# Flamingo-style gated block with routed experts: a reordered preamble, and pass one two half batches ahead

### What is the reference?

```python
def xattn(x, ctx):                       # heads of D = 8, scale 1/sqrt(D)
    q, k, v = heads(x@Wq+bq), heads(x@Wk+bk), heads(x@Wv+bv)
    y = softmax(causal(q k^T * scale)) v
    qc, kc, vc = heads(x@Wcq+bcq), heads(ctx@Wck+bck), heads(ctx@Wcv+bcv)
    y = y + softmax(qc kc^T * scale) vc
    return merge(y) @ Wp + bp

def ffn(x):                              # top-1 routing over E = 8 experts
    p = softmax(x @ Wr + br); idx = argmax(p); gate = max(p)
    xn = layernorm(x) * ln_g + ln_b
    return gate * (relu(xn @ W1[idx] + b1[idx]) @ W2[idx] + b2[idx])

x = x + tanh(g_xattn) * xattn(layernorm(x), ctx)
x = x + tanh(g_ffn) * ffn(layernorm(x))
```

### Which lines change?

The transposed and the normalised x get a buffer for each of the four chunks in place of two in turn, and the rests three in place of two. Values are projected a chunk later than the queries and keys and count on a semaphore of their own. The fills of key buffers 2 and 3 go from GpSimd to the end of ScalarE's preamble. The order of VectorE, ScalarE and TensorE in the preamble is rewritten, with eight matmuls whose result is not used at its start, and all pieces are made ahead of the first reduction. Pass one runs for two half batches ahead of the loop, and in the loop for 2b+2 and 2b+3. The transfers of the first half batch's shifts are issued ahead of the third batch's load. The core of the diff:

```diff
-        xh = part(2 * CT * C, 1)[0].rearrange("p (a i c) -> p a i c", a=2, i=CT)
-        xT = part(2 * CT * P, 1)[0].rearrange("p (a t) -> p a t", a=2)
+        xh = part(nchunk * CT * C, 1)[0].rearrange("p (a i c) -> p a i c", a=nchunk, i=CT)
+        xT = part(nchunk * CT * P, 1)[0].rearrange("p (a t) -> p a t", a=nchunk)
...
@@ sync
             load(1)
+            shifts(0, 0, 0)
             load(2)
-            shifts(0, 0, 0)
             shifts(1, 0, 1)
             load(3)
@@ gpsimd
+            rstd_of(0)
+            rstd_of(1)
+            pool.wait_ge(s_xh, 2)
+            pool.memset(Vz[:], 0.0).then_inc(s_vz, 1)
             pool.memset(Vcz[:], 0.0).then_inc(s_vz, 1)
-            pool.memset(Vz[:], 0.0).then_inc(s_vz, 1)
-            rstd_of(0)
...
+            for c in range(2, nchunk):
+                rstd_of(c)
             for c in range(1, nchunk):
-                rstd_of(c)
-            write_pieces(pool, 1)
-            fill_keys(pool, pool.tensor_copy, 2)
-            write_pieces(pool, 2)
-            fill_keys(pool, pool.tensor_copy, 3)
-            write_pieces(pool, 3)
+                write_pieces(pool, c)
@@ scalar
             xT_copy(0)
             act.wait_ge(s_wp, 2)
-            for c in range(nchunk):
+            for n in range(3):
+                first_piece(n)
+            act.wait_ge(s_ctxT, 1)
+            act.copy(ctxT, pb(7)[0:TC, :]).then_inc(s_ctxs, 1)
+            second_piece(0)
+            xT_copy(1)
+            second_piece(1)
+            first_piece(3)
+            second_piece(2)
+            for c in range(1, nchunk):
                 for j in range(3):
                     n = place_of(c, j)
                     first_piece(n)
-                    if n:
-                        second_piece(n - 1)
...
+                    second_piece(n - 1)
+                value_copy(c - 1)
+                if c < nchunk - 1:
+                    xT_copy(c + 1)
                 if c == 1:
+                    context_value_copy()
                     load_queries(act, 0)
             second_piece(3 * nchunk)
+            value_copy(nchunk - 1)
+            for slot in (2, 3):
+                fill_keys(act, act.copy, slot)
...
-                    if m and k in (3, 7) and 2 * b + 3 + k // 4 < 2 * B:
-                        maxima(2 * b + 3 + k // 4)
+                    if m and k in (3, 7):
+                        maxima(2 * b + 2 + k // 4)
...
-                    if m and k == 1:
-                        shift1(2 * b + 2)
+                    if cur and k == 1:
+                        shift1(2 * b + 1)
...
                     if m and k == 5:
-                        shift1(2 * b + 3)
+                        shift1(2 * b + 2)
...
             maxima(1)
-            shift1(1)
-            maxima(2)
@@ vector
-            rest_of(0)
-            for n in range(1, 4):
+            for n in range(3):
+                rest_of(n)
+            third_piece(0)
+            stats(2)
+            third_piece(1)
+            rest_of(3)
+            third_piece(2)
+            xhat(2)
+            rest_of(4)
+            third_piece(3)
+            rest_of(5)
+            third_piece(4)
+            stats(3)
+            rest_of(6)
+            third_piece(5)
+            xhat(3)
+            rest_of(7)
+            third_piece(6)
+            dve.wait_ge(s_bmm, 1)
+            dve.tensor_tensor(att_bias[:], pb(6)[:, 0:C], bp_bc, ALU.add).then_inc(s_abias, 1)
+            for n in range(8, 3 * nchunk + 1):
                 rest_of(n)
                 third_piece(n - 1)
...
+            third_piece(3 * nchunk)
...
-            for hf in range(3):
+            for hf in range(2):
                 for j in range(4):
                     reduce(hf, j)
                     if hf and j == 2:
                         shift2(hf - 1)
                 maxima(hf)
-                if hf == 0:
-                    for n in range(10, 13):
-                        rest_of(n)
-                        if n > 10:
-                            third_piece(n - 1)
-                    third_piece(12)
...
-            body(6, True, True, True, True, False)
+            body(6, True, True, True, True, True)
@@ tensor
+            stay_busy(8)
+            transposes(0)
+            pe.wait_ge(s_wp, 2)
+            project_chunk(0)
+            context_T()
+            transposes(1)
+            pe.wait_ge(s_ctxs, 1)
+            pe.matmul(pb(6), w_ck, ctxT, start=True, stop=True).then_inc(s_kcps, 1)
+            project_chunk(1)
+            values(0)
+            transposes(2)
+            context_values()
...
+            project_chunk(2)
+            transposes(3)
+            values(1)
+            project_chunk(3)
+            values(2)
+            values(3)
...
                     if p1a and k < 4:
-                        pass1(2 * b + 3, b + 1, 1, k)
...
+                        pass1(2 * b + 2, b + 1, 0, k)
                     if p1b and k >= 4:
...
-                        pass1(2 * b + 4, b + 2, 0, k - 4)
+                        pass1(2 * b + 3, b + 1, 1, k - 4)
...
-                    if p1a and k == 1:
-                        max_T(2 * b + 2)
+                    if cur and k == 1:
+                        max_T(2 * b + 1)
...
-                        max_T(2 * b + 3)
+                        max_T(2 * b + 2)
...
-            body(6, True, True, True, True, True, False)
+            body(6, True, True, True, True, True, True)
```

More of the change, by code:

```diff
@@ L143, in build @@
         cpiece = part(3 * B * TC // 2, 1)[0].bitcast(BF16).rearrange("p (i t) -> p i t", i=3)
+        rest_c = part(512, 1)[0]
         ones_c = sb("ones_c", [P, 2])
@@ L234, in build @@
         s_pr = sem("projections_done")
+        s_vpr = sem("values_projected")
         s_p1 = sem("first_piece_done")
@@ L300, in score_banks @@
         def score_banks(hf, j):
-            if isinstance(hf, int) and hf < 3:
+            if hf < 2:
                 g = 4 * hf + j
@@ L320, in item @@
             c, j = ((n - 1) // 3, (n - 1) % 3) if n > 3 else (0, n)
-            return (pb(1 + j), b_col[:, j:j + 1], rest[:, n % 2, :],
+            turn = (n - (n > 3)) % 3
+            return (pb(1 + j), b_col[:, j:j + 1], rest_c if turn == 2 else rest[:, turn, :],
                     [piece[c % 3][:, j, i, :] for i in ((2, 1, 0) if j == 1 else (0, 1, 2))])
@@ L611, in _ @@
             act.activation(tanh_g[:], gate_x, ACT.Tanh).then_inc(s_tanh, 1)
-            act.wait_ge(s_ctxT, 1)
-            act.copy(ctxT, pb(7)[0:TC, :]).then_inc(s_ctxs, 1)
             def xT_copy(c):
                 act.wait_ge(s_xTp, c + 1)
-                if c >= 2:
-                    act.wait_ge(s_pr, 4 * (c - 1))
-                act.copy(xT[:, c % 2], pb(5 * (c % 2))).then_inc(s_xT, 1)
+                act.copy(xT[:, c], pb(5 * (c % 2))).then_inc(s_xT, 1)
             def first_piece(n):
@@ L625, in first_piece @@
                 else:
-                    act.wait_ge(s_pr, 4 * ((n - 1) // 3) + (n - 1) % 3 + 1 if n > 3 else n + 1)
+                    act.wait_ge(s_pr, n if n > 3 else n + 1)
                 if n > 9:
@@ L634, in second_piece, with value_copy, context_value_copy @@
                 act.copy(pieces[1], rest_n).then_inc(s_p2b, 1)
+            def value_copy(c):
+                act.wait_ge(s_vpr, c + 1)
+                act.copy(v_all[:, 2 * c:2 * c + 2].rearrange("p b k c -> p (b k c)"), pb(4)).then_inc(s_v, 1)
+            def context_value_copy():
+                act.wait_ge(s_vcps, 1)
+                act.wait_ge(s_vz, 6)
+                for hh in range(2):
+                    own = slice(64 * hh, 64 * hh + 64)
+                    ins = act.copy(Vcz[own, :, :, 16 * hh:16 * hh + D],
+                                   pb(7)[own].rearrange("p (b n d) -> p b n d", n=NP, d=D))
+                ins.then_inc(s_vc, 1)
             xT_copy(0)
             act.wait_ge(s_wp, 2)
-            for c in range(nchunk):
+            for n in range(3):
[8 more added lines that the diff above has]
+            for c in range(1, nchunk):
                 for j in range(3):
@@ L813, in xhat @@
                 dve.wait_ge(s_rstd, c + 1)
-                if c >= 2:
-                    dve.wait_ge(s_xTp, c - 1)
                 for i in range(CT):
                     t = CT * c + i
-                    ins = dve.tensor_scalar(xh[:, c % 2, i, :], x_sb[:, t, :], mv[:, t, 0:1], rstd[:, t:t + 1],
+                    ins = dve.tensor_scalar(xh[:, c, i, :], x_sb[:, t, :], mv[:, t, 0:1], rstd[:, t:t + 1],
                                             ALU.subtract, ALU.mult)
@@ L825, in rest_of @@
                 dve.wait_ge(s_p1, n + 1)
[L826 to L829, removed]
+                if n >= 4:
+                    dve.wait_ge(s_p3, n - 3 if n < 7 else n - 2)
                 dve.scalar_tensor_tensor(out=rest_n, in0=psum, scalar=bias, in1=pieces[0],
@@ L1000, in body @@
                     if (p1a and k < 4) or (p1b and k >= 4):
```

(85 more changed lines are left out.)

### Where does the old version spend its time?

The page is one execution under the profiler, slowest core; times in us unless marked ns, Lnnn a source line. Parts: engine busy times, 40 slices in busy tenths (PEclk is TensorE's granted clock), DMA queues, the critical chain, the costliest instruction groups (busy, mean ns, idle before and its releaser), DMA issues.

```text
span 276.0 us, 8796 instructions
## 1 busy us (share of the span) xinstructions
PE 226.9 (82%) x3184; PEld 163.2 (59%) x3184; DVE 189.0 (68%) x593; ACT 154.2 (56%) x304; POOL 120.7 (44%) x207
## 2 busy tenths in 40 slices
PE   0896259277979999999999999998768899999950
PEld 0454035256656767777667776665333499999950
DVE  3786666998867688897979979262557056667650
ACT  7494413414656566667666686776220288888810
POOL 8300766470023151363653627473764014545460
PEclk9997959687999999999999999999997999999995
DMA  5445989853965092653920000398016323333200
GB/s 166 98 98 185 156 217 271 229 184 56 141 99 122 15 151 38 101 96 88 134 62 2 26 22 6 84 385 302 1 41 194 95 61 100 99 98 93 87 13 0
DMA packets 31846, 30.47 MB, mean 110 GB/s; under 512 B 11852, under 2 KB 27025, under 8 KB 30972
## 3 DMA queue, kind: packets, MB, share of 16 engines
q1 hardware_dynamic: 28411, 21.86, 35.0%
q0 software_dynamic: 2656, 6.71, 7.1%
q10 hardware_dynamic: 737, 1.35, 2.5%
HBM read 19.91 MB, written 10.18 MB: 109 GB/s over the span
## 4 chain that ended last, share of the span: by engine, by line
PE 52%; DVE 19%; DMA 6%; issue 6%; SPq 5%; ACT 4%; POOL 3%; DVEq 2%; ACTq 1%; POOLq 0%
PE ps_all L1232 7%; PE ps_all L1199 6%; PE ps_all L1256 6%; DVE top L881 6%; PE ps_all L1426 5%; PE ps_all L1435 4%; PE ps_all L1164 4%; PE ps_all L1269 3%; DVE probs L818 3%; DMA QQ<-shift_a 2%; PE ps_all L1224 2%; PE ps_all L1251 2%; PE ps_all L1228 2%; PE ps_all L1174 2%; PE ps_all L1203 2%
## 5 line engine op out<-in xcount | busy, mean ns | idle before, releaser
L881 DVE TENSOR_REDUCE top<-ps_all 128x6 f32<-128x384 f32 (+1 forms) x128 | 73.2, 617 | 17.7 <-PE ps_all L1203 17.1
L667 ACT ACTIVATE probs<-ps_all 128x896 f32<-128x896 f32 x64 | 58.6, 917 | 23.6 <-PE ps_all L1224 22.2
L1199 PE MATMUL ps_all<-K,QQ 100*64 100x128 bf16 (+3 forms) x512 | 43.2, 272 | 6.9 <-DVE w L830 4.9
L594 POOL DMA_INDIRECT out<-probs x23 | 22.6, 984 | 35.3 <-DVE probs L1112 33.7
L1232 PE MATMUL ps_all<-QQ,K 100*64 100x256 bf16 (+3 forms) x512 | 34.2, 240 | 3.2 <-DVE shift_b L895 2.0
L516 POOL TENSOR_SCALAR Vz<-v_all,side 128x128 f32<-128x128 f32 x32 | 19.0, 604 | 34.0 <-PE ps_all L1251 34.0
L1203 PE MATMUL ps_all<-causal,ident_bf 128*64 128x128 bf16 x256 | 29.7, 227 | 0.4 <-issue 0.4
L1199 PEld LDWEIGHTS ps_all<-K,QQ 100*64 100x64 bf16 x512 | 22.4, 115 | 12.2 <-DVE top L881 5.9
L1097 DVE TENSOR_TENSOR probs<-ps_all,cols 128x512 f32<-128x512 f32 x23 | 15.9, 692 | 19.8 <-PE ps_all L1426 18.9
L1224 PE MATMUL ps_all<-ident_bf,causal 128*64 128x128 bf16 x256 | 29.0, 223 | 0.0
L1232 PEld LDWEIGHTS ps_all<-QQ,K 100*64 100x64 bf16 x512 | 20.7, 111 | 13.5 <-issue 7.1
(11 more groups left out here) (171 smaller groups left out, 439.1 us busy)
## 6 DMA issues: line engine op xcount, KB each, us to landing
probs<-xs_scr SPq DMA_DIRECT2D x23, 129.0 KB, 2.1
QQ<-q_scr SPq DMA_DIRECT2D x7, 416.0 KB
q_scr<-w POOLq DMA_DIRECT2D x12, 192.0 KB, 6.0
w<-in_w SPq DMA_DIRECT2D x1, 2048.0 KB, 10.2
QQ<-q_scr SPq DMA_DIRECT2D x14, 128.0 KB
K<-k_scr SPq DMA_DIRECT2D x8, 192.0 KB
k_scr<-w POOLq DMA_DIRECT2D x6, 192.0 KB, 5.8
x_sb<-in_x SPq DMA_DIRECT2D x4, 256.0 KB, 4.0
```

Of the source, the lines that this page charges most:

```text
L594: pool.indirect_dma_start(out=out, out_offset=bass.IndirectOffsetOnAxis(ap=yg[v][:, C:C + 1].bitcast(U32), axis=0), in_=yg[v][:, 0:C], in_ ...
L667: act.activation(probs[:, k, :].rearrange("p (a t) -> p a t", a=2)[:, :, 0:BW], pb(2 + 2 * (k % 2), 2).rearrange("p (a t) -> p a t", a=2)[ ...
L881: dve.tensor_reduce(top[:, hf % 2, j, to], pb(at[i])[:, 0:64 * n].rearrange("p (g k) -> p g k", k=64), AX_X, ALU.max).then_inc(s_red, 1)
L1199: pe.matmul(pb(bank)[rows, col:col + 64 * (u + 2)], q[:, 64 * u:64 * u + 64], k[:, 0:64 * (u + 2)], start=(col == 0), stop=False, skip_gro ...
```

### How fast was the old version?

| | before |
|---|---|
| median of 3 runs | 280.64 us |
| profiled execution, own time | 277.77 us |
| its span | 276.0 us |
| TensorE busy | 226.9 us (82%) |
| VectorE busy | 189.0 us (68%) |
| ScalarE busy | 154.2 us (56%) |
| GpSimd busy | 120.7 us (44%) |
| mean granted TensorE clock | 0.945 |

### What was expected?

It took a gapped chain of VectorE and its partners to bound the kernel until about 79 us, then TensorE in the batch loop. Gains of 11.2 us less 4.2 of costs gave 7.0 us, so 273.6 us, between 266 and 283.

### Did it help?

New time over old: 1.063, so slower.

The change makes the kernel slower: 298.09 us (median of five runs) against 279.11 us (median of five now, two more than above), a ratio of 1.063 with a 95% interval of 1.057 to 1.069.

What follows compares the result with a forecast made beforehand.

Steps and rivals of the forecast that it cites:

- The gain up to the loop: Preamble, until about 79 us: fill off GpSimd 3.85 us, last pieces before the reduction about 3, one reduction fewer 4.35; together 11.2.
- The pass one that returns in the seventh batch: Batch loop: pass one taken out of the preamble comes back, partly hidden beside a full TensorE, costing half of 4.35, 2.2 us.
- 2 us of new waits, in the first two batches: Loop start: shifts have three steps between transpose and use in place of seven, counted as 2 us lost.
- the strongest way to the other side: Whole loop: shift lands late, 1 us of TensorE lost per 14 half batches, giving 288 us; slower by over 1% had 0.18.

### Why was the prediction wrong?

The prediction was 273.6 us, 7 us faster; the kernel became 19 us slower.

The main cause of the loss is that the shift of a half batch is now used three steps of the loop after its transpose, in place of seven, while its small transfer meets the load of a later batch's queries and keys and then takes 4.1 to 5.9 us to land, where it takes 1.94 alone. It takes both. With only the loads inside the loop left out, the kernel went from 298.09 to 277.21 us, and batches 1 to 5 from 104.3 to 83.4 us, what they took before the change to a hundredth. With the loads kept, the new preamble kept and the seven steps put back, batches 1 to 5 took 83.4 us as well.

What held:
- The gain up to the loop was put at 11.2 us: 3.85 for the normalisation that a GpSimd fill had stretched, about 3 of a wait for the last projections, 4.35 for a half batch's reduction. The loop starts 11.8 us earlier. That the sum came so near is partly luck: at the second half batch's pass one the gain is already 9.5 us (44.06 in place of 53.52), not the 6.85 of the first two terms, and from there to the loop it grows by 2.4, not 4.35; TensorE now waits 2.90 us there for the first shift. With the new preamble and the old distance of seven steps the loop started 6.0 us earlier and the kernel took 275.24 us (between 0.968 and 0.989 of before).
- The pass one that returns in the seventh batch was put at 2.2 us, half of a reduction, and the half was a guess. The last two batches take 29.06 us in place of 26.85, which is 2.2.

The step that failed is the price of the shorter distance between a shift's transpose and its use, the term "2 us of new waits, in the first two batches". It measured 8.5 us in batch 0 and 20.9 in batches 1 to 5. The mechanism was even named, as the strongest way to the other side, but at 1 us for each of 14 half batches, and without the condition that decides: a load in flight. The row for it was at hand. A shift transfer took 6.79 us to land behind a load. What the change leaves between a shift's making and its use can be read off a batch without loads: made at 176.03 us, used at 180.10, so about 4.1 us. Unloaded, 1.15 us of issue and 1.94 to land fit into that (they overlap by half a microsecond); behind a load, 0.5 to 2.6 us of waiting for the issue, 1.2 of issue and 4.1 to 5.9 to land don't, and batches 1 to 4 all issue such a load. The prediction set the shorter lookahead in steps beside a landing time in microseconds, and never turned the one into the other.

Not all of the 20.9 us is waiting. TensorE's waits at the starts of batches 2 to 5 are 3.28, 3.42, 3.54 and 3.04 us, together 13.3. After such a wait its granted clock is low: from 160 to 170 us, behind the wait of 3.04, the mean was 0.66, partly at 1.2 GHz in place of 2.4, in a stretch in which it was busy 9.35 of 10 us, and four matmuls that take 0.38 us took 0.59. Batch 5, with no load of its own, still took 19.45 us against 16.90.

In batch 0 the second half's shift landed 7.4 us after its issue, behind the load of batch 2, and TensorE waited 6.4 us. That it is the same cause is read from the trace; no run took this load away. The 3.8 us behind the last pass two (90.4 against 86.6) stay open: with the loop's loads left out they were there as well, and with the new preamble alone 2.1 of them. They fall after the experts' first matmuls, whose first 10 us ran at a granted clock of 0.83 after the change and with the loads left out, and of 1.00 before and with the new preamble alone.

### What carries over to other kernels?

A lookahead is a time budget: turn the steps that a change takes away into microseconds, and compare them with the whole path of the small transfer, from its making through the issue queue to its landing, measured beside the bulk transfers it will meet and not alone. A transfer that hid for seven steps showed 1.3 us of waiting, once, in the profile before, so its landing time has to be looked up, not inferred from the absence of waits. Moving the small transfer to another queue did not take it out of the bulk's way here; it also freed the bulk to start at another time, which was a worse one.

### What did the runs show of the hardware?

A shift is two transfers of 8 KB, and landed 1.94 to 1.99 us after its issue with no load beside it, 4.1 to 7.4 us behind a load (480 KB of keys and 800 of queries), and 4.7 to 7.2 us beside one even from another engine's queue. The Trainium skill, DMA: Bandwidth & Descriptors, section "Issuing engines are not separate DMA queues", says that transfers begun by different engines end up on the same 16 transfer engines and interleave, and that a second issuing engine saves only the time to issue; the run with the shifts on ScalarE's queue agrees as far as the landing goes, with 6.01 us where 1.94 was the time alone.

The four instructions of the fourth normalisation took 4.97 us while GpSimd issued transfers and then filled a key buffer, and 1.23 us with the fill on ScalarE, though GpSimd was issuing transfers beside them then too (23.81 to 25.65 us). Of the 4.97 us a single instruction took 4.09, from 33.01 to 37.10 us, and the larger copy of the fill ended at 37.01. The Trainium skill, SBUF — State Buffer, section "Who interferes with whom", says that only the port pair that VectorE and GpSimd share makes engines wait for each other at the SBUF, for whole instructions at a time; one instruction held until the fill ends fits that, though it began two microseconds before the fill is shown to begin, and no run moved the fill alone.
